# Two kinds of stage end with a barrier by semaphores alone

**Trace summary.** One profiled execution on the slowest core, in us unless ns is written; L12 is line 12 of the kernel. 1 busy time (PEld: TensorE's weight loads), 2 busy tenths in 40 slices (PEclk: granted clock), 3 DMA queues, 4 the chain that ended last, 5 costly groups with the idle time before them and its releaser, 6 DMA issues. The chain is left out here.

```text
span 3638.9 us, 75985 instructions
## 1 busy us (share of the span) xinstructions
PE 3204.0 (88%) x32286; PEld 2952.3 (81%) x32286; DVE 2072.1 (57%) x2285; ACT 782.2 (21%) x2004; POOL 230.6 (6%) x323
## 2 busy tenths in 40 slices
PE   3788877878559999787999999699999997999899
PEld 3468876878559999456999999679999996899766
DVE  6666548999542222553666766326767663566511
ACT  0534441020223444440110100120101102100232
POOL 0000000000012222001000100100001001000000
PEclk9879988999679999898999999899999998999989
DMA  3233355433156555401665655326656553755020
GB/s 115 45 53 51 48 73 138 113 98 107 42 189 233 185 180 174 87 18 52 174 160 150 171 139 153 82 69 167 169 143 174 145 142 95 182 139 139 13 61 28
DMA packets 178697, 427.02 MB, mean 117 GB/s; under 512 B 72623, under 2 KB 106675, under 8 KB 176993
## 3 DMA queue, kind: packets, MB, share of 16 engines
q1 hardware_dynamic: 161074, 385.77, 40.5%
q0 software_dynamic: 13904, 33.84, 3.0%
q10 hardware_dynamic: 3399, 2.76, 0.3%
HBM read 368.26 MB, written 54.02 MB: 116 GB/s over the span
## 5 line engine op out<-in xcount | busy, mean ns | idle before, releaser
L1825 PE MATMUL g1a_ps<-HX,g1a_x 125*125 125x129 f32 (+2 forms) x5200 | 573.7, 273 | 1.8 <-ACT HX L1750 1.8
L1825 PEld LDWEIGHTS g1a_ps<-HX,g1a_x 125*125 125x125 f32 x5200 | 573.6, 188 | 2.0 <-ACT g1a_grow L1782 2.0
L1825 PE MATMUL g2a_ps<-HX,g2a_x 125*125 125x129 f32 (+2 forms) x5200 | 572.1, 272 | 1.8 <-ACT HX L1750 1.8
L1825 PEld LDWEIGHTS g2a_ps<-HX,g2a_x 125*125 125x125 f32 x5200 | 571.9, 188 | 2.0 <-ACT g2a_grow L1782 2.0
L1696 DVE SCALAR_TENSOR_TENSOR g1a_x<-g1a_grow,g1a_least_row,g1a_ct 125x3125 f32<-125x3125 f32 (+2 forms) x104 | 347.6, 3349 | 177.3 <-PE g1a_ps L1825 160.3
L1696 DVE SCALAR_TENSOR_TENSOR g2a_x<-g2a_grow,g2a_least_row,g2a_ct 125x3125 f32<-125x3125 f32 (+2 forms) x104 | 347.7, 3349 | 175.9 <-PE g2a_ps L1825 159.5
L1825 PE MATMUL g0a_ps<-HX,g0a_x 125*61 125x65 f32 (+1 forms) x10000 | 316.0, 227 | 78.3 <-issue 51.3
L1825 PEld LDWEIGHTS g0a_ps<-HX,g0a_x 125*61 125x61 f32 (+1 forms) x10000 | 308.4, 141 | 85.9 <-issue 83.8
L1696 DVE SCALAR_TENSOR_TENSOR g0a_x<-g0a_grow,g0a_least_row,HX 125x3125 f32<-125x3125 f32 (+2 forms) x104 | 340.8, 3346 | 33.8 <-PE g0a_ps L1825 22.7
L1825 PE MATMUL g3a_ps<-HX,g3a_x 125*125 125x129 f32 (+2 forms) x2600 | 286.2, 272 | 1.7 <-ACT HX L1750 1.7
L1825 PEld LDWEIGHTS g3a_ps<-HX,g3a_x 125*125 125x125 f32 x2600 | 286.0, 188 | 1.8 <-ACT g3a_grow L1782 1.8
(11 more groups left out here) (574 smaller groups left out, 3531.3 us busy)
## 6 DMA issues: line engine op xcount, KB each, us to landing
HX<-counted SPq DMA_DIRECT2D x100, 683.6 KB
g1a_ct<-counted SPq DMA_DIRECT2D x100, 683.6 KB
g2a_ct<-counted SPq DMA_DIRECT2D x100, 683.6 KB
moe_wa<-in_L_ffn_W SPq DMA_DIRECT2D x56, 1024.0 KB
counted<-HX SPq DMA_DIRECT2D x12, 1367.2 KB
HX<-counted SPq DMA_DIRECT2D x100, 79.3 KB
g1a_ct<-counted SPq DMA_DIRECT2D x100, 79.3 KB
g2a_ct<-counted SPq DMA_DIRECT2D x100, 79.3 KB
```

Of the source, the lines that this page charges most:

```text
L1825: return nc.tensor.matmul(ps[64 * j:64 * j + b - a, c, col:col + f1 - f0], x[:, (step * J + j) % XR, t * R + a:t * R + b], HX[:, sb, gr * ...
```

**Timings so far.**

- median of 3 runs: 3633.24 us (3632.86 to 3634.46)
- profiled execution, its time: 3641.01 us
- profiled execution, its span: 3638.9 us
- TensorE matmul busy: 3204.0 us, 88%
- VectorE busy: 2072.1 us, 57%
- ScalarE busy: 782.2 us, 21%
- GpSimd busy: 230.6 us, 6%
- mean granted TensorE clock: 0.936 of full speed

**Task.**

```python
def _gat(x, ei_src, ei_dst, W, a_src, a_dst, b, heads, out_ch, concat):
    ...
    e = jax.nn.leaky_relu(al_s[src] + al_d[dst], 0.2)
    emax = jax.ops.segment_max(e, dst, num_segments=n)
    ee = jnp.exp(e - emax[dst])
    denom = jax.ops.segment_sum(ee, dst, num_segments=n)
    alpha = ee / (denom[dst] + 1e-16)
    out = jax.ops.segment_sum(h[src] * alpha[:, :, None], dst, num_segments=n)
...
# L0_ffn: 8 experts, the best 2 of each row
h = jax.nn.gelu(jnp.einsum('end,edh->enh', xe, W1) + b1[:, None, :], approximate=False)
y = jnp.einsum('enh,ehd->end', h, W2) + b2[:, None, :]
sel = jnp.take_along_axis(jnp.transpose(y, (1, 0, 2)), top_idx[:, :, None], axis=1)
out = (weights[:, :, None] * sel).sum(axis=1)
...
edge_index = jnp.stack([src, dst])
x = x + _L0_gnn_ref(...) + _L0_mix_ref(...)      # one attention (g0)
x = x + _L0_ffn_ref(...)                         # the experts (moe)
x = x + _L1_gnn_ref(...) + _L1_mix_ref(...)      # three attentions (g1, g2, g3)
x = x + _L1_ffn_ref(...)
```

**Change tried.** A stage that says that its stores are awaited opens its block with `no_gpsimd_drain=True` and ends with a barrier by semaphores alone. The attention stage and the experts' stage say so; every other stage keeps what it had. The clearing of the semaphores between the two (L63) stays in all.

```diff
-    def block(self):
-        return self.ctx.enter_context(self.nc.Block())
+    def block(self, stores_awaited=False):
+        self.stores_awaited = stores_awaited
+        return self.ctx.enter_context(self.nc.Block(no_gpsimd_drain=stores_awaited))
 
     def __exit__(self, *exc):
         self.ctx.close()
         if exc[0] is None and self.sems:
             self.nc.clear_and_free_semaphores(self.sems)
-            self.nc.all_engine_barrier()
+            self.nc.all_engine_barrier(sem_only=self.stores_awaited)
...
 (stage_gat_sums)
-        block = s.block()
+        block = s.block(True)
...
 (stage_routed)
-        block = s.block()
+        block = s.block(True)
```

**Estimate beforehand.** The prediction took GpSimd's drain alone to bound the ends of g1a, g2a and the experts' stage. 5.3 + 5.3 + 6.4 = 17.0 us, plus some tenths for barriers; 3633.24 - 17.2 gives 3616 us, range 3610 to 3629 us.

**Outcome.** New time over old: 0.9949, so faster.

The changed kernel takes 3615.39 us (median, 3613.26 to 3616.22) where the kernel before takes 3633.05 us in the runs beside it: a ratio of 0.9949, with a 95% interval of 0.9935 to 0.9963, or 17.7 us less (by the interval, 13 to 24 us). The forecast was 3616 us. Ratios here leave out one slow execution, of 6738.35 us, of the kernel with the change in the experts' stage alone, which its median still counts.

What follows compares the result with a forecast made beforehand.

Steps and rivals of the forecast that it cites:

- g1a and g2a: At the ends of these two stages, leaving out GpSimd's 5.29 us drain was to gain 5.3 us each.
- the mis-sized term: At the end of the experts' stage, the estimated gain was 6.4 us, not the whole 10.4 us.
- a fixed part of any drain: In the experts' stage's last drain, 5.29 us was supposed to be the same fixed part as in g1a and g2a.
- the landing of the last scatter: At the experts' stage's end, the scatter was to have landed by about 1472.8 us, if 5.29 us was fixed.
- Lighter barriers: At the ends of the changed stages, barriers by semaphores alone were to gain some tenths of a us.
- the ends of g0a and g3a: GpSimd issues no transfers there and its drain ends long before the stage does, so nothing was to be gained.
- The way to the other side: In the semaphore clearing, the remaining drain would take over the fixed 5.29 us, leaving the time at about 3632 us.
- 17.0 and some tenths: Over the whole kernel, 5.3 + 5.3 + 6.4 = 17.0 us less, and some tenths from lighter barriers.
- the three terms of the forecast: Gains at the ends of g1a, g2a and the experts' stage: 5.3, 5.3 and 6.4 us.

**Why the total was right and one term was not.**

**The main cause.** The gain comes from leaving out the drain on GpSimd at the end of three blocks (the experts' stage, g1a and g2a); of the rest of the change no gain shows in the time. With the drain left out and the ordinary barrier kept, the kernel took 3612.65 us; with the drain kept and only the barrier by semaphores alone, 3629.41 us, beside 3631.37 us before. With the drain alone written back into GpSimd's stream at these three ends, the kernel took 3628.22 us, and the next stage's first read again began 11.27, 8.83 and 8.65 us after the last issue of the experts' stage, g1a and g2a, as before (11.36, 8.88, 8.82), where the changed kernel has 2.47, 3.74 and 3.49 us.

**g1a and g2a: right.** The forecast put 5.3 us on each, since a drain of 5.29 us began after the stores had been waited for and every engine stood behind it. The gaps, from the last issue on GpSimd to the next stage's first read, shrank by 5.14 and 5.33 us. The drain gave no more certainty than the waits ahead of it: the Trainium skill, "DMA: Bandwidth & Descriptors", section "Two DMAs through the same engine are not ordered", says that once a transfer's full semaphore increment has arrived its data has landed. The trace agrees as far as it goes: GpSimd's waits were over by 2319.4 us, 2.2 us after the last store's issue, and the drain came behind that, to 2324.7 us; in those 5.3 us the core's DMA engines moved nothing (0 GB/s).

**The experts' stage: the mis-sized term.** The forecast took 5.29 us as a fixed part of any drain, put the landing of the last scatter about 4 us after its issue (at 1472.8 us, with 1472.9 in the subtraction), and so credited this end with 6.4 us. The gap shrank by 8.9 us. The step that failed is the fixed part. With three more drains put into the stores of g1a and g2a, so that 16 transfers instead of 64 lay behind the last one, it fell from 5.29 to 1.36 us. An estimate from these rows: 5.287 us / 64 = 0.083 us a transfer, and for the 112 gathers and scatters of the experts' stage 9.25 us; its drain ended at 1478.1 us, 9.2 us after the last issue ended at 1468.90 us. The bytes would not fit: 6.4 MB of stores against 14.7 MB of gathers and scatters is a ratio of 2.3, the two drains stand at 9.2 / 5.29 = 1.7, the transfers at 112 / 64 = 1.75. The packets of GpSimd's DMA queue would fit as well, with 5376 against 3136 a ratio of 1.71, and no run tells transfers from packets.

The scatter itself had landed within 1.5 us of the end of its issue: in the changed kernel SyncE waits 0.7 us for it and then starts the next stage's first read. The profile before shows it too. Behind the last scatter the core's DMA engines move nothing from 1470 us on, and no engine is busy, while the drain lasts to 1478.1 us (stretch, its length, busy time of PE, PEld, DVE, ACT and POOL, granted TensorE clock, DMA share, GB/s):

```profile
1469.00:1470.00 1.00, 0.00 (x0) 0.00 (x0) 0.00 (x0) 0.00 (x0) 0.00 (x0) 0.73 0.37 131
1470.00:1479.00 9.00, 0.00 (x0) 0.00 (x0) 0.00 (x0) 0.00 (x0) 0.00 (x0) 0.50 0.00 0
```

So the landing that the forecast put at 1472.8 us could have been read before the change.

**Lighter barriers: next to nothing, as forecast.** The forecast added some tenths for them, 0.2 us in its sum. With the lighter barrier alone the ratio was 0.9999 (0.9988 to 1.001), and the three gaps were 0.2 us shorter together. At the ends of g0a and g3a, where GpSimd issues no transfer, nothing was gained, as the forecast said: from VectorE's last result to the next stage's first work on VectorE it was 0.92 us before and 1.36 us after the change at g0a, and to the next stage's first read 0.99 and 0.96 us at g3a.

**The way to the other side that the forecast named: its condition did not hold.** By it the cost would fall to the next drain, in the clearing of the semaphores, and leave the time at 3632 us. That drain took at most 0.99 us, and that where it also stood behind a scatter's issue of 0.96 us; the next drain behind the clearing took 0.04 us, with the ordinary barrier restored as well.

**Why 17.0 and some tenths still met 17.7.** The gaps sum to 19.4 us less, 2.4 us more than the three terms of the forecast. From the experts' last scatter to the end the profiled execution is 17.5 us shorter; without the three gaps that stretch lay between 2141.0 and 2144.5 us in seven kernels, and the 1.9 us between the two sums are inside that spread. The time itself, 13 to 24 us less by its interval, can't tell 17.2 from 19.4 us. That the forecast landed within 1 us of the median is thus partly luck.

**What to carry to other kernels.**

Look in the trace for drains on GpSimd at the ends of stages in which it issues transfers: they don't count as busy time, and every engine waits behind them at the barrier. Where each of those transfers is awaited by its semaphore, by the stage itself or by the first reader, the drain can go (here the scatters' semaphores are cleared not by the experts' stage but by the next one, which waits for them); where it must stay, an earlier drain in an idle stretch of GpSimd takes most of its length off the end: three drains more in the experts' stage, g1a and g2a each brought their last ones from 10.41 to 3.57 us and from 5.29 to 1.36 us. A lighter barrier without that is not worth the edit here.

**What the runs showed of the hardware that was not expected.**

A drain on GpSimd behind stores that have all landed still takes time by the number of transfers issued since the drain before, or by their packets, about 0.083 us a transfer here (5.29 us for 64, 1.36 us for 16). The clearing of the semaphores, made of drains and of instructions that clear them, takes away that debt at almost no cost: behind it, the drain of the stage after the experts took 0.04 us, with 112 transfers issued and no other drain since. Which of the two kinds does that, and why the other drains pay, no run here tells.

The part of the kernel ahead of all this varies by nearly as much as the change is worth: in the profiled executions of the seven kernels the experts' last scatter was issued at 1452.30 to 1467.94 us, a spread of 15.6 us. Between the traces of the kernel before and of the changed one, 7.3 us of the 10.74 us by which this scatter comes earlier lie in g0a's products (386.1 us before, 378.8 us after, first to last start), a stretch that the change doesn't touch. What makes it vary was not tried.
